# Attention's order, loads and turns; a route in pieces with 16-bit one-hot tables

## The diff under test

X arrives in four transfers, and the route's norm is done in two halves. The parts of w1 and w3 are no longer made ahead: VectorE makes them for each span from the whole weights. The one-hot tables are laid with the choice as the last axis, all their operands are 16-bit (a table COUNT, made once by ScalarE, holds the numbers), and the second product of the tile table moves from GpSimd to VectorE. In attention, score loads stand before the store of queries and keys, the first norm is finished on VectorE instead of GpSimd, V's zeros are set by GpSimd instead of VectorE, and the units in whose shadow each projection, copy, turn and statistic is issued are shifted.

```diff
 route:
-ln = layernorm(n + "ln", c, tiles=TILES, halves=1)
+ln = layernorm(n + "ln", c, tiles=HALF, halves=2)
-TILE1 = sb(n + "TILE1", [P, TILES, 2, SLOT_TILES], BF16, c)
-TILEX = sb(n + "TILEX", [P, TILES, 2, 2, SLOT_TILES], BF16, c)
-ROW1 = sb(n + "ROW1", [P, TILES, 2, P], BF16, c)
+TILE1 = sb(n + "TILE1", [P, SLOT_TILES, CHOICES], BF16, c)
+TILEX = sb(n + "TILEX", [P, 2, SLOT_TILES, CHOICES], BF16, c)
+ROW1 = sb(n + "ROW1", [P, P, CHOICES], BF16, c)
 ...
-sp.dma_start(X[:], x_tok).then_inc(loaded["x"], 16)
+for q in range(PIECES):
+    some = slice(q * TPP, (q + 1) * TPP)
+    sp.dma_start(X[:, some, :], x_tok[:, some, :]).then_inc(x_in[q], 16)
 ...
-ln.stats(dve, 0, 0, lambda u: X[:, u, :])
-ln.finish(dve, nc.vector, 0, 0)
-for t in range(TILES):
-    nc.vector.tensor_scalar(XN[:, t, :], X[:, t, :], ...)
+for h in range(2):
+    ...
+    ln.stats(dve, h, h, lambda u: X[:, h * HALF + u, :])
+    ln.finish(dve, nc.vector, h, h)
+    dve.wait_ge(ln.ready, h + 1)
+    for u in range(HALF):
+        t = h * HALF + u
+        nc.vector.tensor_scalar(XN[:, t, :], X[:, t, :], ...)
 ...
-TILE1 = HIGHB (last axis broadcast) is_equal IOTA (fp32); TILEX[..., 0, :] = TILE1 * partition
+by_tile = [P, SLOT_TILES, CHOICES]
+ch.link(nc.vector.tensor_tensor(TILE1[:], HIGHB[:].unsqueeze(1).broadcast_to(by_tile),
+                                COUNT[:, 0:SLOT_TILES, :], ALU.is_equal))
+nc.vector.tensor_scalar(TILEX[:, 0], TILE1[:], CT[:, CONST["partition"]], None, ALU.mult).then_inc(tile_t, 1)
+nc.vector.tensor_tensor(TILEX[:, 1], TILE1[:], TILEB[:].unsqueeze(1).broadcast_to(by_tile),
+                        ALU.mult).then_inc(tile_t, 1)
 for q in range(PIECES):
-    ROW1[:, some] = LOWB (last axis broadcast) is_equal IOTA (fp32)
+    nc.vector.tensor_tensor(ROW1[:, :, some], LOWB[:, some].unsqueeze(1).broadcast_to([P, P, CHOICES // PIECES]),
+                            COUNT[:, :, some], ALU.is_equal).then_inc(rows_ready, 1)
 ...
 ScalarE, k == 0:
+TILEB = Copy(TILENO); COUNT = Copy(IOTA broadcast to [P, P, CHOICES])     # before the first XT copy
-WS high part of w1, w3 = Copy(...), 128x4096 each
 TensorE:
-nc.tensor.matmul(INV, ROW1[:, t, j, :], TILEX[:, t, j], ...)
+nc.tensor.matmul(INV, ROW1[:, :, i], TILEX[:, :, :, i], ...)
 GpSimd:
-WS low part of w1, w3 (k == 0), 128x4096 each; TILEX[..., 1, :] = TILE1 * TILENO

 run_experts, VectorE, weights(i):
-nc.vector.tensor_copy(WC[:, i % 2:i % 2 + 1], WS[:, bass.ds(expert, 1)]).then_inc(w_ready, 1)
+whole = WS[:, bass.ds(expert, 1)]
+nc.vector.tensor_copy(WC[:, i % 2:i % 2 + 1, G1:G3 + 1], whole).then_inc(w_high, 1)
+dve.wait_ge(w_high, i + 1)
+nc.vector.tensor_tensor(WC[:, i % 2:i % 2 + 1, L1:L3 + 1], whole,
+                        WC[:, i % 2:i % 2 + 1, G1:G3 + 1].bitcast(F32), ALU.subtract).then_inc(w_ready, 1)

 attention, SyncE:
+if s + 3 < STEPS:
+    load_score(s + 3)
 if g == 0 and b + 1 < B:
     store_qk(b + 1)
-if s + 3 < STEPS:
-    load_score(s + 3)
 VectorE:
 stats(0)
+ln.finish(dve, nc.vector, 0, 0)
 stats(1)
-V = 0, V's last column = 1            # moved to GpSimd, after the zeros of KPAD
 units in a step: low 1,2 -> 1,3; add_out 2 -> 3; stats g 2, 1 -> g 1, 3;
     normalise_ctx before unit 4's maximum -> after unit 3's
 ScalarE: high 1,4 -> 2,5; cn_copy 1 -> 2; v_copy 3 -> 4; normalise 4 tiles at 7 -> one each at 6, 7, 8, 9
 TensorE: project 0,3 -> 1,4; values 2 -> 3; project_out 4 -> 5; turn_ctx 7 -> 8; turn_cn g 0, 9 -> g 1, 0
```

More of the change, by code:

```diff
@@ L28 @@
 SLOT_TILES = SPANS * SPAN
+CHOICES = 2 * TILES
 EPS_LN, EPS_RMS = 1e-5, 1e-6
@@ L219, in experts @@
             with ExitStack() as inner:
-                loaded = {s: sem(f"{n}{s}_loaded") for s in ("x", "table", "gate", "w1", "w3", "w2", "rest")} if k == 0 else None
+                loaded = {s: sem(f"{n}{s}_loaded") for s in ("table", "gate", "w13", "w2", "rest")} if k == 0 else None
                 EID = sb(n + "EID", [1, SPANS], I32, inner)
@@ L232, in route @@
             with ExitStack() as c:
-                ln = layernorm(n + "ln", c, tiles=TILES, halves=1)
+                HALF = TILES // 2
+                ln = layernorm(n + "ln", c, tiles=HALF, halves=2)
                 XN = sb(n + "XN", [P, TILES, D], F32, c)
@@ L249, in route @@
                 SLOTI, HIGH, LOW = (sb(n + s, [P, TILES, 2], I32, c) for s in ("SLOTI", "HIGH", "LOW"))
-                HIGHB, LOWB = (sb(n + s, [P, TILES, 2], BF16, c) for s in ("HIGHB", "LOWB"))
-                TILE1 = sb(n + "TILE1", [P, TILES, 2, SLOT_TILES], BF16, c)
-                TILEX = sb(n + "TILEX", [P, TILES, 2, 2, SLOT_TILES], BF16, c)
-                ROW1 = sb(n + "ROW1", [P, TILES, 2, P], BF16, c)
+                HIGHB, LOWB = (sb(n + s, [P, CHOICES], BF16, c) for s in ("HIGHB", "LOWB"))
+                flat = lambda v: v[:].rearrange("p t j -> p (t j)")
+                TILE1 = sb(n + "TILE1", [P, SLOT_TILES, CHOICES], BF16, c)
+                TILEX = sb(n + "TILEX", [P, 2, SLOT_TILES, CHOICES], BF16, c)
+                ROW1 = sb(n + "ROW1", [P, P, CHOICES], BF16, c)
                 TOKENF = sb(n + "TOKENF", [P, SLOT_TILES], F32, c)
@@ L258, in route @@
                 INV = ps(n + "INV", [P, 2, SLOT_TILES], F32, c)
-                (xn_ready, turned, xt_ready, logits_done, num_ready, choice_ready, ranks_done, route_link, tiles_ready,
+                (xn_ready, turned, xt_ready, logits_done, num_ready, choice_ready, ranks_done, route_link,
                  rows_ready, inverse_done, xn_stored) = (sem(n + s) for s in (
                     "xn_ready", "turned", "xt_ready", "logits_done", "num_ready", "choice_ready", "ranks_done",
-                    "route_link", "tiles_ready", "rows_ready", "inverse_done", "xn_stored"))
+                    "route_link", "rows_ready", "inverse_done", "xn_stored"))
                 tile_t = sem(n + "tile_t")
                 if k == 0:
-                    w_high = sem(n + "w_high")
+                    counts_ready = sem(n + "counts_ready")
+                    x_in = [sem(f"{n}x_in{q}") for q in range(4)]
                 wide = lambda v: v.unsqueeze(2).broadcast_to([P, TILES, E])
@@ L274, in _ @@
                         if k == 0:
-                            sp.dma_start(X[:], x_tok).then_inc(loaded["x"], 16)
+                            for q in range(PIECES):
+                                some = slice(q * TPP, (q + 1) * TPP)
+                                sp.dma_start(X[:, some, :], x_tok[:, some, :]).then_inc(x_in[q], 16)
                             sp.dma_start(CT[:, 0:SCAN_TABLES], consts[:, 0:SCAN_TABLES]).then_inc(loaded["table"], 16)
                             sp.dma_start(GW[:], gate_w).then_inc(loaded["gate"], 16)
-                            sp.dma_start(WS[:, :, 1, :], w1.rearrange("e p f -> p e f")).then_inc(loaded["w1"], 16)
-                            sp.dma_start(WS[:, :, 3, :], w3.rearrange("e p f -> p e f")).then_inc(loaded["w3"], 16)
+                            sp.dma_start(WS[:, :, 0, :], w1.rearrange("e p f -> p e f")).then_inc(loaded["w13"], 16)
+                            sp.dma_start(WS[:, :, 1, :], w3.rearrange("e p f -> p e f")).then_inc(loaded["w13"], 16)
                         for b in range(B):
@@ L288, in _ @@
                             sp.dma_start(VEC[:], vecs).then_inc(loaded["rest"], 16)
+                            sp.wait_ge(loaded["w13"], 32)
                             sp.wait_ge(loaded["w2"], 16)
@@ L294, in _ @@
                     def _(dve):
-                        if k == 0:
-                            dve.wait_ge(loaded["x"], 16)
-                        ln.stats(dve, 0, 0, lambda u: X[:, u, :])
-                        ln.finish(dve, nc.vector, 0, 0)
-                        for t in range(TILES):
-                            nc.vector.tensor_scalar(XN[:, t, :], X[:, t, :], ln.mean(0, t), ln.rstd(0, t), ALU.subtract,
-                                                    ALU.mult).then_inc(xn_ready, 1)
+                        for h in range(2):
+                            if k == 0:
+                                for q in range(h * PIECES // 2, (h + 1) * PIECES // 2):
+                                    dve.wait_ge(x_in[q], 16)
+                            ln.stats(dve, h, h, lambda u: X[:, h * HALF + u, :])
[3 more added lines that the diff above has]
+                                t = h * HALF + u
+                                nc.vector.tensor_scalar(XN[:, t, :], X[:, t, :], ln.mean(h, u), ln.rstd(h, u), ALU.subtract,
+                                                        ALU.mult).then_inc(xn_ready, 1)
                         ch = Chain(dve, route_link)
@@ L351, in _ @@
                         ch.link(nc.vector.tensor_scalar(LOW[:], SLOTI[:], P - 1, None, ALU.bitwise_and))
[L352 to L358, removed]
@@ L359, in _ @@
-                        dve.sem_inc(tiles_ready, 1)
-                        ch.link(nc.vector.tensor_scalar(TILEX[:, :, :, 0, :], TILE1[:], CT[:, CONST["partition"]], None,
```

(104 more changed lines are left out.)

## What the kernel has to compute

```python
x = x + 0.5 * moe(layernorm(x))            # experts(0)
x = x + scan_attention(layernorm(x))       # scan layer
x = x + 0.5 * moe(layernorm(x))            # experts(1)
x = x + 0.5 * shifted_ffn(layernorm(x))
x = x + attention(layernorm(x))
x = x + 0.5 * shifted_ffn(layernorm(x))

def moe(x):                                # E = 8 experts, F = 512, top 2 of 8
    logits = x @ gate_w
    mult, sel = sparse_mixer_routing(logits)
    w = sum(mult[:, :, None] * (sel[:, :, None] == arange(8)), axis=1)
    h = silu(einsum('th,ehf->etf', x, w1)) * einsum('th,ehf->etf', x, w3)
    return einsum('etf,efh,te->th', h, w2, w)

def attention(x):                          # 16 heads of 8, causal
    Q, K, V = einsum('bsm,qhdm->qbhsd', x, W_qkv)
    attn = softmax(where(causal, Q @ K.T, -1e30) / sqrt(8))
    return concat_heads(attn @ V) @ W_o.T
```

## The kernel as it stood

| | |
|---|---|
| median, lowest, highest of 3 runs | 1,444.79, 1,442.81, 1,449.39 us |
| the profiled execution, its span | 1,451.07, 1,449.3 us |
| TensorE matmul, weight load busy | 1,046.4 (72%), 776.7 us (54%) |
| VectorE, ScalarE, GpSimd busy | 889.2 (61%), 529.7 (37%), 468.9 us (32%) |
| mean granted clock of TensorE | 0.871 |
| expert weights, VectorE cast of 128x2048 (L508) | 78 times, mean 1,241 ns, 96.8 us |
| expert products, VectorE 128x512 (L521) | 156 times, mean 687 ns, 107.2 us |
| inverse matmuls in the first route (L436) | 64 times, mean 275 ns, 6.6 us |
| statistics of the first route wait for X (L168) | 11.0 us |
| exponentials of attention, ScalarE (L1338) | 320 times, mean 601 ns, 184.3 us |

### Its profile

How to read it: one execution, slowest core, us unless ns; L and a number is a source line. 1 busy time by engine, 2 the same in 40 slices (tenths; PEclk the granted TensorE clock), 3 DMA queues, 4 the chain that set the end, 5 groups by cost and what they waited for, 6 DMA issues and landing times. The chain is left out here.

```text
span 1449.3 us, 20705 instructions
## 1 busy us (share of the span) xinstructions
PE 1046.4 (72%) x6676; PEld 776.7 (54%) x6676; DVE 889.2 (61%) x1950; ACT 529.7 (37%) x1026; POOL 468.9 (32%) x646
## 2 busy tenths in 40 slices
PE   3229999936656551799995565579878888889585
PEld 3219999932322251799995344235444444445254
DVE  5786656525888659565653784545555655656375
ACT  1203333323344310233332232245554544545432
POOL 0436555337776102655542774010110110100000
PEclk9999999977788655899998687789999999999878
DMA  8102222211010020222221111433233233232002
GB/s 275 53 5 61 54 58 52 45 51 37 20 28 15 0 59 0 51 53 56 56 52 41 53 51 52 124 98 120 67 110 121 68 110 110 76 101 80 19 1 58
DMA packets 83428, 92.13 MB, mean 64 GB/s; under 512 B 20480, under 2 KB 53504, under 8 KB 83264
## 3 DMA queue, kind: packets, MB, share of 16 engines
q1 hardware_dynamic: 74240, 72.23, 16.8%
q0 software_dynamic: 9088, 18.63, 5.5%
HBM read 61.19 MB, written 30.67 MB: 63 GB/s over the span
## 5 line engine op out<-in xcount | busy, mean ns | idle before, releaser
L1338 ACT ACTIVATE a_PT<-a_scoret 128x512 f32<-128x512 f32 x320 | 184.3, 601 | 208.0 <-PE a_scoret L1432 107.1
L498 POOL DMA_INDIRECT m_XB<-xs_scratch,m_TOKEN x156 | 198.0, 1269 | 171.7 <-PE m_xp L592 116.4
L1232 DVE TENSOR_REDUCE a_RAW<-a_score 128x4 f32<-128x1024 f32 x128 | 155.3, 1219 | 147.9 <-PE a_score L1422 116.4
L521 DVE TENSOR_TENSOR m_H<-m_up,m_G 128x512 f32<-128x512 f32 x156 | 107.2, 687 | 135.5 <-issue 122.9
L1432 PE MATMUL a_scoret<-a_QPAD,a_K 128*128 128x512 f32 x320 | 158.2, 495 | 34.1 <-ACT a_PT L1338 31.9
L1419 PE MATMUL a_score<-a_KPAD,a_Q 128*128 128x512 f32 x320 | 157.1, 497 | 28.0 <-DMA a_KPAD<-qk_scratch 25.9
L658 POOL DMA_INDIRECT c_GB<-ys_scratch,SLOT x128 | 123.9, 968 | 99.7 <-issue 35.7
L622 PE MATMUL m_yp<-W,m_H 128*128 x1248 | 152.2, 275 | 1.9 <-DVE m_H L521 1.9
L622 PEld LDWEIGHTS m_yp<-W,m_H 128*128 128x128 f32 x1248 | 146.2, 192 | 2.3 <-issue 2.3
L566 ACT ACTIVATE m_G<-m_gp 128x512 f32<-128x512 f32 x156 | 93.2, 598 | 147.0 <-PE m_gp L605 146.2
L508 DVE CAST m_WC<-WS 128x2048 fp32r x78 | 96.8, 1241 | 20.9 <-PE m_up L605 6.1
(11 more groups left out here) (306 smaller groups left out, 2207.2 us busy)
## 6 DMA issues: line engine op xcount, KB each, us to landing
ys_scratch<-m_Y SPq DMA_DIRECT2D x78, 128.0 KB, 1.8
qk_scratch<-a_HI SPq DMA_DIRECT2D x32, 256.0 KB, 3.1
a_Q<-qk_scratch SPq DMA_DIRECT2D x32, 256.0 KB
a_K<-qk_scratch SPq DMA_DIRECT2D x32, 256.0 KB
a_KPAD<-qk_scratch SPq DMA_DIRECT2D x128, 48.0 KB
a_QPAD<-qk_scratch SPq DMA_DIRECT2D x128, 48.0 KB
WS<-in_w_dram SPq DMA_DIRECT2D x2, 2048.0 KB, 12.6
xs_scratch<-m_XN SPq DMA_DIRECT2D x16, 256.0 KB, 2.4
```

The source lines that it names most:

```text
L498: nc.gpsimd.indirect_dma_start(XB[:, i % IN, t, :], None, XS, bass.IndirectOffsetOnAxis(ap=TOKEN[:, at:at + 1], axis=0)).then_inc(rows_in[ ...
L521: nc.vector.tensor_tensor(H[:, i % 2, half, :], up[half][:], G[:, half, :], ALU.mult).then_inc(h_ready, 1)
L1232: nc.vector.tensor_reduce(out.rearrange("p o j -> p (o j)"), read, axis=AX.XY, op=ALU.max).then_inc(max_done, 1)
L1338: nc.scalar.activation(PT[:, s % 2, u, :], scoret[u % 2][:], ACT.Exp, scale=SCALE).then_inc(exp_done, 1)
```

## Measured

New time over old: 0.9452, so faster.

The kernel after takes 1,366.09 us, the median of four runs (1,364.98 to 1,371.37), against 1,444.59 us before: a ratio of 0.9452, 95% interval 0.9423 to 0.9481, 78.5 us less. The profiled execution spans 1,364.2 us (before 1,449.3), with a mean granted clock of TensorE of 0.892 of full speed (before 0.871). The one before took 1,451.07 us, 6.5 above its median, so the spans differ by 85.1 us and the medians by 78.5.

The account below looks back on a forecast made before the run. It took VectorE's serial chain to bound the first route, VectorE's one-hot tables both routes, and TensorE attention. Savings of 17 + 6 + 22 + 20 = 65 us, less a few for strided reads, gave 1,384 us; range 1,358 to 1,414.

Parts of the forecast that it names:

- 20 us from attention: Attention, limited by TensorE: loading scores before the store, with the other shifts, was counted to save 20 us.
- 45 from the two routes: Both routes: 17 us from the first route's four VectorE passes, 6 from input in quarters, 22 from one-hot tables.
- Loading first should save most of the 25.9 us for padded keys; with the other shifts 20 us: Attention: TensorE waited 25.9 us for padded keys behind the query and key store; loads first plus other shifts save 20 us.
- Without GpSimd's weight subtracts beside them, VectorE's four passes in the first route cost 1.7 instead of 18.8 us: First route: two is_equal and two multiply passes over 256 columns, freed of GpSimd's 17.8 us of subtracts, save 17 us.
- Input in quarters, 6 us: Input: statistics and turns begin before all of it has landed, where they waited 11.0 us; 6 us saved.
- 11 us from the one-hot tables in each route; TensorE's strided reads may return a few: Both routes: VectorE's serial tables fall from 24.1 to 13 us, 22 us in all; TensorE's 64 strided reads may return part.
- Experts: nothing: Experts: the split adds 0.5 us of VectorE work a span, off TensorE's path, so nothing was counted.

## Review

### Why the prediction was right in sum and wrong in its parts

The forecast was 1,384 us (1,358 to 1,414), 20 us from attention and 45 from the two routes. It came to 1,366.09 us, 78.5 us less than before, and the parts were the other way round: with attention's edits alone the kernel before took 1,385.59 instead of 1,447.81 us, 62.2 us less, which leaves some 16 us for all the rest. The main cause is one moved line of attention, worth 34.0 us, that the forecast did not price.

- **Main cause, missed.** In attention's 32 steps, once in each of six sequences, the statistics of a later sequence were taken so late that ScalarE stood 3.8 us for GpSimd's norm, could turn out no exponentials, and TensorE stood 4.3 us behind it, and then ran some 5 us at a granted clock of 0.50, half of full speed. Taking the statistics a group earlier, one line, saved 34.0 us (1,414.75 against 1,448.78); putting it back into the changed kernel cost about 27. The trace of the kernel before has the row, TensorE waiting 31.9 us for exponentials, the largest of its waits in attention; the forecast priced the second largest and did not ask what ScalarE was waiting for.
- **"Loading first should save most of the 25.9 us for padded keys; with the other shifts 20 us": mis-sized.** 10.4 of the 25.9 us came once, ahead of the steps. With the score loads put first and nothing else, the kernel before lost 10.8 us of waits in the steps but 19.5 us of time, since TensorE's work itself went 9.3 us faster at the higher clock. That and the earlier statistics together saved 48.0 us; the rest of the attention function brings it to 62.2, and the 10.1 us of waits for the normalised context went with it. Which of the other moved units did that was not tried.
- **A wait was priced at its length.** The 20 us for attention held nothing for the clock behind a wait. Over the steps TensorE lost 45.2 us of idle time and 20.1 us of busy time, the granted clock going from 0.94 to 1.00.
- **"Without GpSimd's weight subtracts beside them, VectorE's four passes in the first route cost 1.7 instead of 18.8 us": right**, four of 0.424 us, 17 us. The Trainium skill's page "SBUF — State Buffer" says in "SBUF: two separate sides" that of a VectorE instruction with two inputs in SBUF and a GpSimd instruction that reads SBUF, the first to start holds a shared port pair to its end and the other waits; the trace agrees, as two of these passes took 9.09 and 8.91 us, each about the length of one 8.9 us subtract, and 0.42 us when GpSimd was idle.
- **"Input in quarters, 6 us": about right.** In the first route VectorE copies the logits 4.0 us earlier (39.50 against 43.46 us). In the second route, with no input to wait for, the halves changed nothing (32.4 us from statistics to logits in both).
- **"11 us from the one-hot tables in each route; TensorE's strided reads may return a few": another step that failed.** VectorE's tables did get 12.4 us faster, but the 64 inverse matmuls went from 6.6 us, mostly beside the tables, to 19.3 us, mostly behind them. From the first table to the tokens each route lost 2 us (25.7 to 27.7 us in the first). With the streamed (moving) operand laid contiguous, the same matmuls took 7.2 us, but VectorE's writes 28.4 us more, and the kernel 1,407.13 us. The same page of the Trainium skill says in "Door 1: The DMA port swizzle" that accesses that leave a 16-byte line of SBUF each time are slower; the trace agrees, at a stride of 128 bytes and a granted clock of 0.50, 302 ns a matmul against 122 ns contiguous.
- **"Experts: nothing": nearly right.** VectorE's cast of 1,241 ns became 709 + 1,225 ns, 54 us in all, and each expert stage grew by 1.6 us. Whether that is this addition or something else was not tried: no run has the split alone.

So the sum was right by luck: the two errors, 42 us too little in attention and some 29 too much in the rest, largely cancel. With the rest as forecast, attention's 62.2 us would have given about 1,342 us, below the range.

### What to carry to other kernels

When the engine that limits a loop waits for another one, follow that one's own wait to its end before pricing the row: here it led over ScalarE to a 6.5 us chain of tiny GpSimd operations that one moved line took off the path. Where such a stall recurs, price it with the clock behind it: in this loop a stall of 4.3 us cost by estimate 6.8, and six of them 41, of which the moved line saved 34.0. And a table laid out for the engine that writes it has to be priced at the engine that reads it.

### What was not expected of the hardware

- VectorE's 16-bit writes at a stride of 312 bytes took 2.2 ns an element with one tensor input and 4.3 ns with two (11.06 and 21.57 us for 4,992 columns), against 0.30 and 0.55 ns contiguous.
- A moving operand of 156 16-bit columns at a stride of 128 bytes made TensorE's matmuls 2.4 times as long at the same granted clock of 0.50 (302 ns each against 128, the stationary operand strided in both). A stationary operand at that stride nearly doubled the weight load at 1.00 (192 against 97 ns), yet the matmuls came hardly further apart (83 against 79 ns).
